# Third layer's experts in a four-layer gated block: all weights loaded at once, first products three experts ahead, the router and its logits moved forward, output biases inside the expert loop

## What was changed

The function `experts` goes; `layer2_experts` holds its own loop. The weights of all 16 experts are loaded in four groups by 8 transfers that are issued in the norm phase, into buffers that stay for the phase. The router's logits are made in the norm phase, a chunk behind the transposes. In the expert phase VectorE starts with softmax and selection, and ScalarE with its exponential. TensorE first makes the first products of three experts (12 chunks, 3 PSUM buffers, 4 buffers `hT` of a whole expert each), then alternates a second product with the first product three experts later. The combine weights are transposed at expert 6, the output biases added at expert 7, both through a PSUM buffer of their own, and the statistics follow each chunk of the last expert. The loops of ScalarE and VectorE are written out. `b1` is laid out so that one transfer brings it. Other norm phases get an empty SyncE program.

```diff
-def norm_phase(nc, io, res, name, transposed=True):
+def norm_phase(nc, io, res, name, transposed=True, router=None):
...
+            @block.sync
+            def _(sp):
+                if router:
+                    router.sync(sp)
+
             @block.tensor
...
                         last.then_inc(turned, 1)
+                        if router and c >= 1:
+                            pe.wait_ge(copied, c)
+                            router.chunk(pe, c - 1)
+                    if router:
+                        pe.wait_ge(copied, NCHUNK)
+                        router.chunk(pe, NCHUNK - 1)
...
-def experts(nc, io, res, name, E, H, act_fn, weights, biases, out_bias, combine, router, beside):
...
 class Router:
...
+    def chunk(self, pe, c):
+        if c == 0 and not self.constants:
+            pe.wait_ge(self.w_in, 48 if self.b_name else 32)
+        for t in range(4 * c, 4 * c + 4):
+            last = pe.matmul(self.psL[:, t, :], self.res.xnT[:, t * P:(t + 1) * P], self.wg[:], start=True, stop=True)
+        last.then_inc(self.logits, 1)
...
-        dve.wait_ge(self.logits, 1)
...
+        dve.wait_ge(self.logits, NCHUNK)
...
+L2_EXPERTS, L2_LOADS = 16, 4
...
+class DenseRouter(SharedRouter):
...
+        self.w1, self.w2 = ph.sb("w1", [P, E, D]), ph.sb("w2", [P, E, D])
+        self.b1, self.b2 = ph.sb("b1", [P, E]), ph.sb("b2", [E, D])
+        self.weights_in = [ph.sem(f"weights_in{g}") for g in range(L2_LOADS)]
+
+    def sync(self, sp):
+        super().sync(sp)
+        io, n = self.io, L2_EXPERTS // L2_LOADS
+        sp.dma_start(self.b1[:], io["L2_b1"]).then_inc(self.weights_in[0], 16)
+        sp.dma_start(self.b2[:], io["L2_b2"]).then_inc(self.weights_in[0], 16)
+        for g in range(L2_LOADS):
+            some = slice(n * g, n * g + n)
+            sp.dma_start(self.w1[:, some, :], io["L2_W1"][some].rearrange("e d h -> d e h")).then_inc(self.weights_in[g], 16)
+            sp.dma_start(self.w2[:, some, :], io["L2_W2"][some].rearrange("e h d -> h e d")).then_inc(self.weights_in[g], 16)
...
 def layer2_experts(nc, io, res):
...
+    LEAD, H_RING, B2_TURN = 3, 3, 6
     with Phase(nc, "f2") as outer:
         combine = outer.sb("combine", [P, E, NTILE])
...
+        router = DenseRouter(outer, io, res, combine)
+        norm_phase(nc, io, res, "n5", router=router)
+        with Phase(nc, "f2e") as ph:
+            ahead = MaskConstants(ph, res.narrow, io)
...
+                @block.tensor
+                def _(pe):
+                    def hide(e, c):
+                        n = e * NCHUNK + c
+                        if n >= H_RING:
+                            pe.wait_ge(acted, n - H_RING + 1)
+                        if c == 0 and e % (E // L2_LOADS) == 0:
+                            pe.wait_ge(weights_in[e * L2_LOADS // E], 64 if e == 0 else 32)
+                        pe.matmul(psH[n % H_RING][:], w1[:, e, :], res.xnT[:, c * CHUNK:(c + 1) * CHUNK], start=True, stop=True).then_inc(hidden, 1)
+
+                    def give(e, c):
+                        m = e * NCHUNK + c
+                        pe.wait_ge(acted, m + 1)
+                        if m >= 2:
+                            pe.wait_ge(added, m - 1)
+                        for t in range(4):
+                            last = pe.matmul(psY[m % 2][:, t, :], hT[e % (LEAD + 1)][:, (4 * c + t) * P:(4 * c + t + 1) * P], w2[:, e, :],
+                                             start=True, stop=True)
+                        last.then_inc(made, 1)
...
+                    for e in range(LEAD):
+                        for c in range(NCHUNK):
+                            hide(e, c)
+                    for e in range(E):
+                        for c in range(NCHUNK):
+                            give(e, c)
+                            if e + LEAD < E:
+                                hide(e + LEAD, c)
+                            if e == B2_TURN:
+                                turn_combine(c)
+                            if e == B2_TURN + 1:
+                                output_bias(c)
+
+                @block.scalar
+                def _(act):
+                    def hide(e):
...
+                            if e > LEAD:
+                                act.wait_ge(made, (e - LEAD - 1) * NCHUNK + c + 1)
+                            act.wait_ge(hidden, n + 1)
+                            act.activation(hT[e % (LEAD + 1)][:, c * CHUNK:(c + 1) * CHUNK], psH[n % H_RING][:], ACT.Relu, bias=b1[:, e:e + 1]).then_inc(acted, 1)
+                            if e == B2_TURN + LEAD:
+                                act.wait_ge(c_turned, c + 1)
+                                act.copy(cT[:, 4 * c:4 * c + 4, :], psB[0:E]).then_inc(c_copied, 1)
+
+                    router.scalar(act)
+                    for e in range(E):
+                        hide(e)
+
+                @block.vector
+                def _(dve):
+                    router.shared(dve)
+                    router.vector(dve)
+                    for e in range(E):
+                        for c in range(NCHUNK):
+                            m = e * NCHUNK + c
+                            dve.wait_ge(made, m + 1)
...
+                            if e == B2_TURN + 1:
+                                dve.wait_ge(b2_made, c + 1)
+                                dve.wait_ge(added, m + 1)
+                                x = res.X[:, 4 * c:4 * c + 4, :]
+                                dve.tensor_tensor(x, psB[:], x, ALU.add).then_inc(b2_added, 1)
+                            if e == E - 1:
+                                dve.wait_ge(added, m + 1)
+                                tile_stats(dve, res, 4 * c, 4, 4 * c, stats_done, aggr_done)
...
-    io["L2_b1"] = shared("sb1", "eb1").reshape(16, 1, P).transpose(0, 2, 1)
+    io["L2_b1"] = shared("sb1", "eb1").T.copy()
...
-                norm_phase(nc, io, res, "n5")
                 layer2_experts(nc, io, res)
```

More of the change, by code:

```diff
@@ L669, in _ @@
             dve.wait_ge(aggr_done, NTILE)
-def experts(nc, io, res, name, E, H, act_fn, weights, biases, out_bias, combine, router, beside):
[L681 to L807, removed]
-                    dve.wait_ge(b2_made, c + 1)
-                    x = res.X[:, 4 * c:4 * c + 4, :]
-                    dve.tensor_tensor(x, psY[c % 2][:], x, ALU.add).then_inc(b2_added, 1)
-                    dve.wait_ge(b2_added, c + 1)
-                    tile_stats(dve, res, 4 * c, 4, 4 * c, stats_done, aggr_done)
-                dve.wait_ge(aggr_done, NTILE)
-            @block.gpsimd
-            def _(pool):
-                ahead.gpsimd(pool)
@@ L820, with __init__ @@
 class Router:
-    def __init__(self, ph, io, res, E, top_k, w_name, b_name):
+    def __init__(self, ph, io, res, E, top_k, w_name, b_name, constants=None):
+        self.constants = constants
         self.io, self.res, self.E, self.top_k, self.w_name, self.b_name = io, res, E, top_k, w_name, b_name
         self.wide = [P, NTILE, E]
-        self.wg, self.bg, self.iota = ph.sb("wg", [P, E]), ph.sb("bg", [P, E]), ph.sb("iota", [P, E])
+        if constants:
+            self.wg, self.iota = constants.wg, constants.iota
+        else:
+            self.wg, self.bg, self.iota = ph.sb("wg", [P, E]), ph.sb("bg", [P, E]), ph.sb("iota", [P, E])
@@ L835, in __init__ @@
         self.sorted_, self.indexed, self.floated, self.hot = (ph.sem(n) for n in ("sorted", "indexed", "floated", "hot"))
+    def chunk(self, pe, c):
[4 more added lines that the diff above has]
+        last.then_inc(self.logits, 1)
     def sync(self, sp):
         io, E, w_name, b_name = self.io, self.E, self.w_name, self.b_name
+        if self.constants:
+            return
         sp.dma_start(self.wg[:], io[w_name]).then_inc(self.w_in, 16)
@@ L848, in tensor @@
             last = pe.matmul(self.psL[:, t, :], res.xnT[:, t * P:(t + 1) * P], self.wg[:], start=True, stop=True)
-        last.then_inc(self.logits, 1)
+        last.then_inc(self.logits, NCHUNK)
     def scalar(self, act):
@@ L856, in vector @@
         wide, b_name, top_k = self.wide, self.b_name, self.top_k
-        dve.wait_ge(self.w_in, 48 if b_name else 32)
-        dve.wait_ge(self.logits, 1)
+        if not self.constants:
+            dve.wait_ge(self.w_in, 48 if b_name else 32)
+        dve.wait_ge(self.logits, NCHUNK)
         if b_name:
@@ L1220, in vector, with __init__ @@
         dve.wait_ge(step, 3)
+L2_EXPERTS, L2_LOADS = 16, 4
+class DenseRouter(SharedRouter):
+    def __init__(self, ph, io, res, combine):
+        super().__init__(ph, io, res, combine)
+        E = L2_EXPERTS
+        self.w1, self.w2 = ph.sb("w1", [P, E, D]), ph.sb("w2", [P, E, D])
[10 more added lines that the diff above has]
+            sp.dma_start(self.w2[:, some, :], io["L2_W2"][some].rearrange("e h d -> h e d")).then_inc(self.weights_in[g], 16)
@@ L1223, in layer2_experts, with turn_combine, output_bias, _ @@
 def layer2_experts(nc, io, res):
-    E = 16
+    E = L2_EXPERTS
+    LEAD, H_RING, B2_TURN = 3, 3, 6
```

(55 more changed lines are left out.)

## The computation

```python
def _L2_ffn_ref(x, router_W, router_b, sW1, sb1, sW2, sb2, eW1, eb1, eW2, eb2):
    E, K, T = 15, 3, 1.0                      # D = H = 128
    xt = x.reshape(n, d)                      # n = 2048
    shared = jax.nn.relu(xt @ sW1 + sb1) @ sW2 + sb2
    logits = xt @ router_W + router_b
    probs = jax.nn.softmax(logits / T, axis=-1)
    top_p, top_i = jax.lax.top_k(probs, K)
    cw = jnp.zeros((n, E), dtype=probs.dtype)
    cw = cw.at[jnp.arange(n)[:, None], top_i].set(top_p)
    h = jax.nn.relu(jnp.einsum('nd,edh->neh', xt, eW1) + eb1)
    ye = jnp.einsum('neh,ehd->ned', h, eW2) + eb2
    routed = jnp.einsum('ned,ne->nd', ye, cw)
    return (shared + routed).reshape(b, l, d)

x = x + jnp.tanh(g_ffn[2]) * _L2_ffn_ref(_layernorm(x, axis=-1), ...)
```

## The kernel as it stood

| what | before |
|---|---|
| median of 3 runs | 1711.75 us |
| the profiled execution's own time | 1703.51 us |
| its span | 1701.5 us |
| PE busy | 1381.4 us (81%) |
| DVE busy | 1074.7 us (63%) |
| ACT busy | 773.3 us (45%) |
| second products, L739, busy | 71.5 us in 512 records |
| first products, L730, busy | 65.3 us in 128 records |
| additions to `X`, L799, busy | 70.9 us in 256 instructions |

### Its profile

How to read it: one execution, slowest core, us unless ns; L and a number is a source line. 1 busy time by engine, 2 the same in 40 slices (tenths; PEclk the granted TensorE clock), 3 DMA queues, 4 the chain that set the end, 5 groups by cost and what they waited for, 6 DMA issues and landing times. The chain is left out here.

```text
span 1701.5 us, 30496 instructions
## 1 busy us (share of the span) xinstructions
PE 1381.4 (81%) x10158; PEld 737.8 (43%) x10166; DVE 1074.7 (63%) x3282; ACT 773.3 (45%) x1089; POOL 649.2 (38%) x429
## 2 busy tenths in 40 slices
PE   5999855517999999999217899997799759999992
PEld 3444344403666666666212333332566513433331
DVE  5887643146766666763757677773455687777735
ACT  3777611115665666653112555555233305555550
POOL 5666403252766666776421221110500152233000
PEclk8999967856999999999556999999699759999995
DMA  4665604336422333400034432410000043212100
GB/s 157 220 225 216 249 7 111 86 55 264 152 84 98 143 137 143 146 4 1 15 83 98 101 78 65 105 24 2 29 19 19 18 91 57 50 37 46 26 2 28
DMA packets 84025, 148.58 MB, mean 87 GB/s; under 512 B 18315, under 2 KB 55334, under 8 KB 80301
## 3 DMA queue, kind: packets, MB, share of 16 engines
q1 hardware_dynamic: 80262, 117.73, 24.1%
q10 hardware_dynamic: 1824, 25.17, 3.8%
q0 software_dynamic: 1808, 3.94, 1.2%
HBM read 99.95 MB, written 46.16 MB: 86 GB/s over the span
## 5 line engine op out<-in xcount | busy, mean ns | idle before, releaser
L1785 DVE CUSTOM_DVE_ANT_0 a_junk<-a_psM,a_madd 128x512 bf16<-128x512 f32 x512 | 332.0, 683 | 99.6 <-issue 96.8
L1731 ACT ACTIVATE a_probs<-a_psE 128x1024 f32<-128x1024 f32 x256 | 262.0, 1023 | 225.1 <-PE a_psE L1622 224.1
L2186 DVE TENSOR_REDUCE a_mx<-a_psM 128x1 f32<-128x512 f32 x236 | 148.2, 669 | 123.9 <-PE a_psM L2011 123.9
L1622 PE MATMUL a_psE<-a_maddT,res_identb 64*128 64x512 bf16 x1024 | 220.8, 387 | 2.1
L1599 PE MATMUL a_psM<-narrow_k_op,narrow_q_op 57*128 57x512 bf16 (+1 forms) x512 | 152.4, 415 | 57.3 <-DMA narrow_q_op<-a_qs 35.9
L190 POOL TENSOR_SCALAR res_xn<-res_X,res_mv,n_rstd 128x128 f32<-128x128 f32 x32 | 26.8, 847 | 388.2 <-DVE n_rstd L176 388.2
L2148 ACT ACTIVATE a_probs<-a_psE 128x1024 f32<-128x1024 f32 x128 | 130.8, 1024 | 85.3 <-PE a_psE L2033 81.8
L1633 PE MATMUL a_psO<-a_probs,narrow_values 128*32 128x256 f32 x2048 | 164.2, 394 | 2.7 <-ACT a_probs L1731 1.1
L1981 POOL TENSOR_TENSOR a_half_sum<-a_probs 128x1024 f32<-128x1024 f32 x64 | 150.7, 2355 | 32.8 <-ACT a_probs L2148 32.6
L2029 PE MATMUL a_psE<-a_qT,a_kT 64*128 64x256 f32 x1024 | 133.4, 380 | 0.0
L2045 PE MATMUL a_psO<-a_probs,a_values 128*64 128x256 f32 x1024 | 124.6, 385 | 0.8 <-ACT a_o_raw L2132 0.8
(11 more groups left out here) (323 smaller groups left out, 2532.5 us busy)
## 6 DMA issues: line engine op xcount, KB each, us to landing
wide_k<-a0a_k_stage SPq DMA_DIRECT2D x32, 512.0 KB, 3.2
wide_v<-a0a_v_stage SPq DMA_DIRECT2D x32, 512.0 KB, 4.3
a_k_part<-wide_k SPq DMA_DIRECT2D x64, 256.0 KB, 3.2
a_kT<-wide_k ACTq DMA_DIRECT2D x6, 2048.0 KB, 8.2
a_values<-wide_v ACTq DMA_DIRECT2D x6, 2048.0 KB, 9.0
keys<-a0a_parts SPq DMA_DIRECT2D x96, 64.0 KB, 2.0
narrow_k_op<-keys SPq DMA_DIRECT2D x32, 192.0 KB
f0e_w<-in_L_W SPq DMA_DIRECT2D x16, 256.0 KB
```

What stands on the lines that cost most here:

```text
L1622: return pe.matmul(psE[s % 2][:, j, :, :], res.identb[group, :], maddT[r][group, s % 2 * 2:s % 2 * 2 + 2, :], start=False, stop=last, skip ...
L1731: act.activation(probs[:, head:head + 2, k:k + 2, :], psE[s % 2][:], ACT.Exp).then_inc(exped, 1)
L1785: dve.tensor_tensor_reduce(junk[j][:], psM[j][:], madd[r][:, t, :], 1.0, -3.0e38, ALU.add, ALU.max, mx[r][:, max_place(h, t):max_place(h, ...
L2186: dve.tensor_reduce(mx[r][:, at:at + 1], max_bank(2 * p + t, j, first), AX.X, ALU.max).then_inc(max_read, 1)
```

## A guess before measuring

TensorE was taken to bound the expert phase, about 116 of 140.3 us; with shorter edges the phase would end at 1334 instead of 1347.3 us, 13 us won, taken as 14: 1698 us, range 1687 to 1707 us.

## On the chip

The edit hardly moved the run time (-0.36%).

| | before | after |
|---|---|---|
| median of 20 runs | 1713.18 us | 1707.15 us |
| lowest and highest | 1706.12 to 1719.21 us | 1701.26 to 1712.25 us |
| ratio after to before, 95% interval | | 0.9964 (0.9952 to 0.9975) |
| span of the profiled execution | 1701.5 us | 1705.7 us |

The change wins 6.0 us; the interval allows 4.3 to 8.2 us (1713.18 times 0.0025 and 0.0048). Forecast were 14 us of win, 1698 us and a range up to 1707 us; the win of 0.36% falls into the case "within 0.5%", which had a chance of 0.16. The profiled execution of before was 4 us shorter than that of after although the medians say the opposite; one of the experiments shows why. So stretches are compared, not spans. The square root on ScalarE that opens each norm phase marks them.

What follows compares the result with a forecast made beforehand.

Steps and rivals of the forecast that it cites:

- within 0.5%: Whole kernel: time after the change differs by at most 0.5% from before; chance 0.16.
- to the first product: Head of the expert phase: logits end near 1202.5 us, first products start at 1203.2 us, 4 us won.
- twelve leading first products: Start of the expert phase: 11 us at half of 1.82 us each, plus about 3 for exponential and low clock.
- 52 pairs of products: Middle of the expert phase on TensorE: about 1.78 us a pair, 92.5 us, to 1310 us.
- wait for the combine weights, with the clock it cost: After the leading products: no time allowed, as VectorE's router chain was to run beneath them.
- combine transposes and output biases inside the loop: In TensorE's bound stretch of the expert phase: they cost about 6 us, to 1316 us.
- twelve last second products and statistics: End of the expert phase: 13 us for the products, 5 for the last expert's statistics, to 1334 us.
- The router's chain runs beneath the leading products: Start of the expert phase: VectorE's chain runs under the leading products, ending near 1217 us, and no longer holds the second expert.
- The head: Before the first products: logits interleaved with transposes, without block change and 5.0 us wait for loads; 4 us won.
- First products made three experts ahead hide the router: Start of the expert phase: twelve leading first products, about 14 us, cover the router's chain on VectorE.
- The tail at VectorE's pace: End of the expert phase: twelve second products run at VectorE's pace, 2.17 us for two chunks, 13 us.
- Half clock for 30 us more, the way to a slower kernel: Expert phase: split head keeps half clock some 30 us more, pairs take 3.6 us, adding 15 to 20 us; ends at 1715 us.

Runs made afterwards that it cites:

- one of the experiments: The kernel before, run and traced once more unchanged; ratio 1.0009 (0.9991 to 1.0026) to the other runs of the same kernel.
- a variant in which the conversion was held for the same 6.92 us: The changed kernel with VectorE's written-out expert loop rolled up into loops again; median 1707.12 us, ratio 0.9965 to the kernel before.

## Review

### Why the prediction was wrong

**The main cause.** The change was forecast to win 14 us and wins 6.0 us. It wins by an earlier start and closer pairs of products, and loses a part again because it moves the router's chain on VectorE under GpSimd's fills of the next attention's buffers. VectorE's conversion of the selected indices from integers to fp32 then takes 6.92 us instead of 0.23 us and ends 0.09 us after the last fill. The combine weights come 18.0 us after the expert phase begins, TensorE stands still for 2.59 us and runs at half clock for a while behind it: 4.4 us of the missing 8 us. With GpSimd's work held until the router was done, and nothing else altered, the conversion took 0.23 us, and the stage, the stretch from the square root of the norm ahead of the experts to that of the next norm, took 145.4 us instead of 150.7 us. Of these 5.3 us, 4.4 us stand behind TensorE's first second product (98.0 us to the last twelve instead of 102.3 us). The rest stands in the twelve leading first products, where TensorE came to full clock sooner (12.27 us instead of 13.24 us); a variant in which the conversion was held for the same 6.92 us made them in 12.03 us, so that part is not the collision's. The Trainium skill ("SBUF — State Buffer", section "Who interferes with whom") says that VectorE and GpSimd share a port pair as an exclusive lock, that a copy or cast on VectorE can need it, and that the one that issues second fully blocks. The traces agree that it is held and not slowed in proportion: the conversion ends with the last fill, while VectorE's 16 MAX8 instructions took the same 1.30 us under the fills as without them. They differ in one point. The same section has the pair held for the whole instruction of the one that came first, but the conversion began 0.2 us into the second of three fills of 3.5 us each and was let in only after the third.

The steps of the prediction, one by one, in us. Both columns start at the square root ahead of the experts and end with the last statistics.

| term | forecast | measured |
|---|---|---|
| to the first product | 14.2 | 13.2 |
| twelve leading first products | 14 | 13.1 |
| 52 pairs of products | 92.5 | 91.0 (52 x 1.75) |
| wait for the combine weights, with the clock it cost | 0 | 4.4 |
| combine transposes and output biases inside the loop | 6 | 7.0 |
| twelve last second products and statistics | 18 | 20.3 |

The terms add up to 144.7 us forecast and 148.9 us measured; the kernel before takes 158.3 us for the same. So 13.6 us of win were forecast here and 9.4 us came: the wait alone is as large as the difference, and the other misses cancel. What else is missing from the 14 us is a rounding up by 0.4 us and the loss outside the stage, below. The 4.4 us is what is left of the 102.3 us from the first second product (1226.62) to the last twelve (1328.95) after the pairs and the biases, and both kernels in which the conversion was not held are 4.4 us shorter there; the 7.0 us is what 47 pairs between 1239.08 and 1328.29 us took beyond 47 x 1.75 us.

- **"The router's chain runs beneath the leading products": this step failed.** The chain was taken to fit beneath the leading products, as its old length of 9.4 us would, and the wait for it at nothing. It took 17.8 us, since its neighbour on GpSimd, which begins with the phase, now ran beside it. In the old timeline the fills stood 8.6 us ahead of the chain; the rows to ask were those of GpSimd.
- **The head: right.** The first products were to start 4 us sooner, as the router's logits would no longer stand behind a change of phase and a wait for loads but between the transposes; they start 4.8 us sooner (18.0 to 13.2 us). The two sources were not told apart: with the logits put back into the expert phase the first products came only 1.0 us later, so 3.9 us come from the router's loads, which are issued in the norm phase and no longer waited for, and 1.0 us from the logits' new place. And that kernel was faster, a stage of 146.9 us, since it also kept fills and conversion apart.
- **First products made three experts ahead hide the router: right in kind.** With one expert of lead instead of three the stage took 155.8 us, 5.1 us more, and the kernel 1713.35 us, level with the one before. That is their worth with the conversion held; with the chain at 9.6 us it was not measured.
- **The tail at VectorE's pace: right mechanism, undersized.** Two chunks take 2.44 us, 2.16 us of adding and 0.28 us of handing two buffers back and forth; the forecast took 2.17 us. For the first eight chunks, which ran so, this is 1.1 of the 2.3 us by which the term was too small. Another 1.1 us passed before VectorE could add the first of them (1330.04 - 1328.95). The last four, with the statistics between their additions, kept VectorE busy as forecast.
- **Half clock for 30 us more, the way to a slower kernel: did not come.** The granted clock was 0.50 for the first 5.7 us of the phase and 1.00 for the 7.6 us behind it; half clock came back only for some 3 us after TensorE's wait.
- **Outside the stage: not in the forecast at all.** The stage won 9.4 to 10.2 us (150.7 us against 160.2 and 160.9 us in two traces of the kernel before). The last layer's attention lost 2.3 to 2.8 us of that: 318.7 us against 316.4 and 315.8 us, all of it at the start of the second pass of its loop over batches. Taken trace against trace this makes a win of 7.1 and 7.3 us, and 6.0 us, with 4.3 to 8.2 us allowed, were measured. Rolling VectorE's expert loop up again moved VectorE's stops there but left the stretch at 319.9 us, so the cause of this part is open.

### What to carry to other kernels

When work moves earlier on one engine, look at what its neighbours do at the new time, above all VectorE's copies and casts against GpSimd's long fills; one wait that holds the fill until the short chain is done was worth 4.4 us here, and the fill cost nothing where it went. Ask of every early start which part of it was waiting and which was work: of the 4.8 us won at the head, 3.9 us were a wait for loads. And compare two traces by stretches between fixed marks, with a second trace of the same kernel, before a difference of spans is explained. When a variant wins, look where in the stretch: a part of its win can stand ahead of everything that the edit touches, as 1.0 us did here.

### What the runs showed of the hardware that was not expected

- A VectorE conversion of 128x128 from uint32 to fp32 that takes 0.23 us took 6.92 us under GpSimd's fills in three kernels (the changed one, the one with first products one expert ahead, the one with VectorE's loop rolled up), and 0.23 us in the three where the two did not meet. The multiply that writes the combine weights, with two inputs on chip, took 1.46 us beside GpSimd's mask operation that reads its input, and 0.64 us with nothing beside it.
- A wait of TensorE of 2.59 us in a stretch at full clock was followed by half clock: eight records of a second product took 2.05 us at 1232.87 us and 1.05 us at 1236.24 us.
- TensorE's twelve leading first products took 13.24, 12.27, 12.77 and 12.03 us in four kernels that have the same instructions there, by when the clock rose from half to full.
- ScalarE and VectorE stood still for some 11 and 14 us in the first layer's experts in every trace but one, and the stretch was 7.6 to 9.6 us longer with these stops. The profile gives only `remote` as what ended them, and no run here says why.
